# A feed-forward block's second norm and last scaling, moved into a later batch

## The chip, the cores and the metric

One core of one Trainium2 chip runs the kernel. The metric is the device time of one execution in microseconds (us), as the median of several runs. TensorE multiplies matrices, VectorE and ScalarE work on rows and read the matmul banks (PSUM), GpSimd (POOL in the rows) does small elementwise work, and SP issues nearly all DMAs. Each engine works through its own list of instructions in order and waits on semaphores.

## The reference

Eight sequences of 256 tokens with 128 features pass four attentions (16 heads of 8) and three feed-forward parts, all in float32. In outline (the two layers' names shortened):

```python
x = x + tanh(g_xattn[0]) * attention0(layernorm(x), ctx)
x = x + tanh(g_ffn[0]) * experts0(layernorm(x))            # 8 experts, the best one
# layer 1, a block in itself, on z = layernorm(x):
h = ln(z + self_attention(z)); h = ln(h + cross_attention(h, ctx))
h = ln(h + relu(h @ fc1_w + fc1_b) @ fc2_w + fc2_b)
x = x + tanh(g_xattn[1]) * h
# then
y = layernorm(x)
u = y + attention3(rmsnorm(y))                              # rotary, causal
x = x + tanh(g_ffn[1]) * (u + experts1(rmsnorm(u)))        # 4 experts, the best two
```

The change concerns the third line of the layer-1 block (`fc1`, `fc2`) with what follows it up to `rmsnorm(y)`.

## The kernel before

A batch is one sequence in one attention; there are 32, numbered 0 to 31: 8 of each attention. Batches 16 to 23 belong to the cross attention of layer 1 (512 keys, 16 slots a batch), 24 to 31 to the rotary attention (256 keys, 8 slots). In each slot TensorE computes the transposed scores (line 1671), ScalarE their exponentials (line 1109), and, for a batch ahead, scores for the maxima only: TensorE writes them into a score bank (lines 1636, 1644), VectorE takes the maximum out of it (lines 1303, 1308). There are three such banks in batches 16 to 23 and two in 24 to 31, so TensorE waits soon when VectorE is late. GpSimd splits each group's maxima into three bfloat16 parts ("maxsplit", lines 1033 to 1039); TensorE transposes these ("maxT", line 1720), ScalarE copies them and SP sends them into the query operand.

All engines run through one list of steps (`STEPS`), built in advance. `body(n)` lists a batch: its 16 positions are spread over its slots (one position a slot with 16 slots, two with 8), a position's steps are put between the slot's score units by `weave`, and steps that need a bank of the rest ("MISC") open a chunk of their own. Every engine takes from the list what is its own and skips the rest, so the order within a position holds for every engine and for SP's queue.

The feed-forward part of layer 1 works in four blocks of 512 tokens, two batches each, written by `ffn_items`. Block i starts in batch 19 + 2i (its first batch), goes on in the next (second) and ends in the one after (third). Its steps: `f.xload` and `f.load` load the operand and the residuals (SP), `f.h` and `f.down` are the two matrix products, `f.back` turns the result back and adds the residual (VectorE, line 1511), `f.stat` 0 takes statistics (lines 1215, 1218) whose reciprocal root GpSimd computes (lines 999 to 1007), `f.center` and `f.scale` finish the norm (lines 1231, 1237), `f.gate` adds it to the main path (line 1523), `f.stat` 1 and `f.again` are the second norm (line 1224), `f.stat` 2 and `f.rms` the root-mean-square norm (line 1244), `f.nT` turns it (TensorE line 1625, ScalarE line 1192). `f.store` 0, 1, 2 write the three results. `f.load` waits until the stores of the block before have landed; the loads of batches 24 to 31 wait for the third store, too.

The last stage's router follows from batch 27 on: `m1.xload` (line 844) waits until all stores of the four blocks have landed, `m1.gate` multiplies (line 1817), and `m1.choose` 0 to 4 pick two experts in small VectorE instructions. The experts themselves run after the last batch (lines 1827, 1834).

Of the kernel before, what the change touches and what calls it, by code (L numbers as in the profile page):

```python
# [15 lines left out]
B = 8  # L16
# [129 lines left out]
def ffn_items():  # L146

    it = {}

    def put(n, p, *steps):  # L150
        it.setdefault((n, p), []).extend(steps)

    for i in range(NBLK):
        n = 2 * B + 2 * i + 3
        put(n, 4, ("f.xload", i, None))
        put(n, 7, ("f.load", i, None))
        put(n, 9, ("f.h", i, 0))
        put(n, 10, ("f.h", i, 1))
        put(n + 1, 0, ("f.down", i, None))
        put(n + 1, 1, ("f.back", i, None))  # L160
        put(n + 1, 2, ("f.stat", i, 0))
        put(n + 1, 4, ("f.center", i, None))
        put(n + 1, 6, ("f.scale", i, None))
        put(n + 1, 8, ("f.gate", i, None))
        put(n + 1, 9, ("f.stat", i, 1))
        put(n + 1, 10, ("f.store", i, 0))
        put(n + 1, 12, ("f.again", i, None))
        put(n + 1, 14, ("f.stat", i, 2))
        put(n + 1, 15, ("f.store", i, 1))
        put(n + 2, 0, ("f.rms", i, None))  # L170
        put(n + 2, 3, ("f.nT", i, None))
        put(n + 2, 4, ("f.store", i, 2))
    for i in range(NBLK - 1):
        n = 3 * B + 2 * i + 3
        put(n, 5, ("m1.xload", i, None))
        if i < 2:
            put(n, 6, ("m1.load", i, None))
        put(n, 10, ("m1.gate", i, None))
        for k in range(5):
            put(n, 11 + k, ("m1.choose", i, k))  # L180
    return it


# [99 lines left out]


FFN_ITEMS = ffn_items()
TILES_AT = (24, 26)
MOE0_ITEMS = moe0_items()
# [1619 lines left out]
```

## Time and profile before

| | |
|---|---|
| median of 3 runs | 1184.67 us (1183.85 to 1188.4) |
| profiled execution | 1191.42 us, of which the span from first to last instruction is 1189.6 |
| TensorE busy | 1061.8 us, 89% |
| VectorE busy | 790.7 us, 66% |
| ScalarE busy | 621.3 us, 52% |
| GpSimd busy | 367.8 us, 31% |
| mean granted clock of TensorE | 0.94 of full |

Rows of a timeline give the start in us from the span's first instruction, the time that a run of equal instructions took, engine, line, operation, output<-input by the program's names, shapes and count, and in brackets how long the engine stood idle before it and what ended that. FB holds the feed-forward block's buffers, lf_ the statistics of its norms, mparts the split maxima, nmax the maxima, att_o the attention's context. A row of busy time by stretches gives the stretch, its length, the busy us of TensorE, its weight loads, VectorE, ScalarE and GpSimd (with instructions), the granted clock, and the DMA engines' share and rate. The granted clock is TensorE's: 1.0 is 2.4 GHz, 0.5 is 1.2 GHz, and a value between is a mean over a stretch with both.

### The profile page before, as it was taken

To read this page: it belongs to the slowest core of one execution; us is meant where nothing else is said; L and a number is where in the kernel's file an instruction comes from. 1 tells how busy PE (TensorE), PEld (TensorE's weight loads), DVE (VectorE), ACT (ScalarE), POOL (GpSimd) and SP (SyncE) were. 2 spreads that over 40 slices of the span, in tenths; PEclk is the share of its full clock that TensorE was granted. 3 is DMA by queue.
4 is the path that set the end of the run, shared out by engine and by line. 5 is a ranking of instruction groups with operands and counts; after the bars stand their busy time and mean duration, and the time that the engine had idled before them with its cause. 6 is when DMAs were issued, how large, how long until landed. Compare 5 with 4: busy or idle time off the path is not lost. (4 is left out here: it accounts for less than half of the span.)

```text
span 1189.6 us, 25293 instructions
## 1 busy us (share of the span) xinstructions
PE 1061.8 (89%) x8548; PEld 654.3 (55%) x8548; DVE 790.7 (66%) x1935; ACT 621.3 (52%) x1331; POOL 367.8 (31%) x982
## 2 busy tenths in 40 slices
PE   4999998899898797788899998997989889899998
PEld 1455554577554585444445554544557567666665
DVE  4688887734877425567688877869766767654443
ACT  1477764655664454455467775655635345543221
POOL 4333331321434322533433333413333435200000
PEclk9999996999996798878899999999988989999999
DMA  6656643654434572654655552543435355311000
GB/s 162 189 158 179 175 145 109 206 164 116 118 115 135 159 224 69 180 157 141 210 172 176 160 175 90 162 132 93 136 98 158 120 158 156 97 28 46 11 26 9
DMA packets 173174, 157.98 MB, mean 133 GB/s; under 512 B 13075, under 2 KB 146835, under 8 KB 172691
## 3 DMA queue, kind: packets, MB, share of 16 engines
q1 hardware_dynamic: 168854, 141.24, 40.1%
q0 software_dynamic: 4192, 15.12, 4.2%
q8 instruction: 70, 1.15, 0.4%
q14 instruction: 58, 0.48, 0.1%
HBM read 91.56 MB, written 66.85 MB: 133 GB/s over the span
## 5 line engine op out<-in xcount | busy, mean ns | idle before, releaser
L1109 ACT ACTIVATE prob<-ps 128x512 f32<-128x512 f32 (+1 forms) x768 | 399.9, 579 | 180.8 <-PE ps L1671 139.0
L1303 DVE TENSOR_REDUCE nmax<-ps 128x1 f32<-128x512 f32 x512 | 328.5, 683 | 78.0 <-PE ps L1636 76.4
L1671 PE MATMUL ps<-Qst,Kst 75*128 75x256 bf16 x1408 | 245.9, 286 | 11.9 <-DMA Qst<-mrow 7.8
L1636 PE MATMUL ps<-Kst,Qst 72*128 72x512 bf16 x512 | 200.3, 406 | 23.0 <-DVE nmax L1303 20.4
L1687 PE MATMUL av_ps<-prob,Vx 128*32 128x256 f32 (+1 forms) x3072 | 220.0, 404 | 0.6 <-ACT FB L1186 0.3
L1671 PEld LDWEIGHTS ps<-Qst,Kst 75*128 75x128 bf16 x1408 | 138.2, 102 | 79.0 <-ACT prob L1109 12.0
L1687 PEld LDWEIGHTS av_ps<-prob,Vx 128*32 128x32 f32 x3072 | 93.1, 115 | 67.7 <-issue 38.1
L1312 DVE TENSOR_REDUCE nmax<-ps 128x2 f32<-128x512 f32 x128 | 85.9, 686 | 53.0 <-PE ps L1650 52.3
L1033 POOL TENSOR_TENSOR mparts<-nmax,zeros 128x8 bf16<-128x8 f32 x122 | 25.0, 205 | 299.8 <-issue 292.9
L1113 ACT ACTIVATE OT<-av_ps 128x256 f32<-128x256 f32 x128 | 49.1, 384 | 119.1 <-PE av_ps L1687 118.6
L1636 PEld LDWEIGHTS ps<-Kst,Qst 72*128 72x128 bf16 x512 | 51.0, 100 | 104.8 <-DVE nmax L1303 51.6
L1308 DVE TENSOR_REDUCE nmax<-ps 128x2 f32<-128x512 f32 (+1 forms) x96 | 65.0, 684 | 39.8 <-PE ps L1646 38.6
L1199 ACT ACTIVATE prob<-ps 128x512 f32<-128x512 f32 x48 | 28.7, 597 | 87.1 <-PE ps L1827 87.1
L1650 PE MATMUL ps<-Kst,Qst 72*128 72x256 bf16 x256 | 56.4, 307 | 18.3 <-DVE nmax L1312 14.2
L1145 ACT ACTIVATE mrow<-ps 12x256 bf16<-12x256 bf16 x128 | 46.5, 363 | 29.0 <-PE ps L1720 27.1
L1644 PE MATMUL ps<-Kst,Qst 72*128 72x128 bf16 (+1 forms) x256 | 49.8, 259 | 6.3 <-DVE nmax L1308 6.1
L1587 DVE SCALAR_TENSOR_TENSOR FB<-ps,comb,FB 128x128 f32<-128x128 f32 x64 | 18.0, 344 | 53.8 <-PE ps L1834 53.8
L1834 PEld LDWEIGHTS ps<-wbig,prob 128*128 128x128 f32 x384 | 45.2, 192 | 9.4 <-issue 9.4
L1650 PEld LDWEIGHTS ps<-Kst,Qst 72*128 72x128 bf16 x256 | 21.1, 104 | 48.0 <-issue 22.8
L1174 ACT ACTIVATE m_hid<-ps,wbig 128x256 f32<-128x256 f32 x88 | 36.3, 470 | 21.3 <-PE ps L1772 21.2
L1504 DVE TENSOR_TENSOR FB<-ps,wbig 128x256 f32<-128x256 f32 x22 | 9.3, 424 | 57.0 <-PE ps L1781 57.0
L1834 PE MATMUL ps<-wbig,prob 128*128 128x128 f32 x384 | 45.6, 275 | 1.1 <-DVE prob L1580 1.1
(198 smaller groups left out, 1677.6 us busy)
## 6 DMA issues: line engine op xcount, KB each, us to landing
q_parts<-qp SPq DMA_DIRECT2D x96, 192.0 KB, 2.5
Qst<-q_parts SPq DMA_DIRECT2D x128, 144.0 KB
k_parts<-kp SPq DMA_DIRECT2D x46, 384.0 KB, 3.5
Kst<-k_parts SPq DMA_DIRECT2D x60, 288.0 KB
k_parts<-kp SPq DMA_DIRECT2D x48, 192.0 KB, 3.3
Kst<-k_parts SPq DMA_DIRECT2D x64, 144.0 KB
ctxT<-in_ctxT SPq DMA_DIRECT2D x16, 256.0 KB, 4.7
xs_rows<-in_blank SPq DMA_DIRECT2D x22, 128.0 KB, 3.8
```

The costliest lines, as they stand in the source:

```text
L1109: act.activation(prob[:, RING_AT[st] % RING, half * 512:half * 512 + w], bank(x)[:, 0:w], ACT.Exp).then_inc(drained(x), 1)
L1113: act.activation(OT[:, n % 2, arg[0], :], av_ps[:, 0:SQ], ACT.Copy).then_inc(av_drained, 1)
L1145: act.activation(mrow[:, arg % 2, :], bank(st)[0:PARTS * GH, :].bitcast(BF16)[:, 0:SQ], ACT.Copy) \
L1303: ve.tensor_reduce(nmax[:, g, u, h % GH:h % GH + 1], bank(st), AX.X, ALU.max, negate=True).then_inc(drained(st), 1)
L1308: ve.tensor_reduce(dst, bank(st).rearrange("p (h k) -> p h k", h=2 if k else GH), AX.X, ALU.max, negate=True).then_inc(drained(st), 1)
L1312: ve.tensor_reduce(nmax[:, g, :, h % GH:h % GH + 1], bank(st).rearrange("p (t k) -> p t k", t=QT), AX.X, ALU.max, negate=True).then_inc(dr ...
L1636: last = pe.matmul(bank(st), Qst[0:ROWS, par, s, u * P:u * P + P], Ks[0:ROWS, par, s, :], start=True, stop=True)
L1644: pe.matmul(o, Qst[0:ROWS, par, h, t * P:t * P + P], Ks[0:ROWS, par, h, 0:w], start=True, stop=False)
L1650: last = pe.matmul(bank(st)[:, t * SQ:t * SQ + SQ], Qst[0:ROWS, par, h, t * P:t * P + P], Ks[0:ROWS, par, h, 0:SQ], start=True, stop=True)
L1671: last = pe.matmul(o, Ks[0:KROWS, par, h, t * P:t * P + P], Qst[0:KROWS, par, h, :], start=True, stop=not a.rope)
L1687: last = pe.matmul(av_ps[VW * hh:VW * hh + VW, SQ - w:SQ], Vx[:, par, t, h, :], prob[:, place, off * SQ:off * SQ + w], start=(t == 0), sto ...
L1834: last = pe.matmul(bank(st)[:, x * D:x * D + D], tokens, w2_1[:, arg, t, :], start=t == 0, stop=t == T1 - 1)
```

## The change

In `ffn_items` the positions of one block's steps change; no step is added or dropped, and every instruction stays as it was. The second norm (`f.again`), the last statistics (`f.stat` 2) and the second and third store move from the second batch into the third, and `f.rms` and `f.nT` go later within it; the steps that stay in the second batch slide by one or two positions. The residuals' load stands at position 10 of the first batch, not 7. The router's first load, gate and choices follow the third store in batch 27; for its later blocks the gate and choices stand one position earlier.

```diff
         put(n, 4, ("f.xload", i, None))
-        put(n, 7, ("f.load", i, None))
+        put(n, 10, ("f.load", i, None))
         put(n, 9, ("f.h", i, 0))
         put(n, 10, ("f.h", i, 1))
         put(n + 1, 0, ("f.down", i, None))
         put(n + 1, 1, ("f.back", i, None))
-        put(n + 1, 2, ("f.stat", i, 0))
-        put(n + 1, 4, ("f.center", i, None))
-        put(n + 1, 6, ("f.scale", i, None))
-        put(n + 1, 8, ("f.gate", i, None))
-        put(n + 1, 9, ("f.stat", i, 1))
-        put(n + 1, 10, ("f.store", i, 0))
-        put(n + 1, 12, ("f.again", i, None))
-        put(n + 1, 14, ("f.stat", i, 2))
-        put(n + 1, 15, ("f.store", i, 1))
-        put(n + 2, 0, ("f.rms", i, None))
-        put(n + 2, 3, ("f.nT", i, None))
-        put(n + 2, 4, ("f.store", i, 2))
+        put(n + 1, 3, ("f.stat", i, 0))
+        put(n + 1, 5, ("f.center", i, None))
+        put(n + 1, 7, ("f.scale", i, None))
+        put(n + 1, 9, ("f.gate", i, None))
+        put(n + 1, 11, ("f.stat", i, 1))
+        put(n + 1, 12, ("f.store", i, 0))
+        put(n + 2, 0, ("f.again", i, None))
+        put(n + 2, 2, ("f.stat", i, 2))
+        put(n + 2, 3, ("f.store", i, 1))
+        put(n + 2, 4, ("f.rms", i, None))
+        put(n + 2, 7, ("f.nT", i, None))
+        put(n + 2, 8, ("f.store", i, 2))
     for i in range(NBLK - 1):
-        n = 3 * B + 2 * i + 3
-        put(n, 5, ("m1.xload", i, None))
+        n, p = 3 * B + 2 * i + 3, 9 if i == 0 else 5
+        put(n, p, ("m1.xload", i, None))
         if i < 2:
-            put(n, 6, ("m1.load", i, None))
-        put(n, 10, ("m1.gate", i, None))
-        for k in range(5):
-            put(n, 11 + k, ("m1.choose", i, k))
+            put(n, p + 1, ("m1.load", i, None))
+        for k, st in enumerate([("m1.gate", i, None)] + [("m1.choose", i, k) for k in range(5)]):
+            put(n + (p + 4 + k) // 16, (p + 4 + k) % 16, st)
```

Here `n` is the block's first batch, 19 + 2i. By the weave, the third batch's `f.stat` 2 stands behind the query split and ahead of the maxima's split in GpSimd's order; in batches 24 and 26 `f.scale` stands behind the second context step, not ahead of it.

## Rows read from the trace of the kernel before

**Rows 1.** The page, first part: busy us (share of the span), instructions.

```profile
PE 1061.8 (89%) x8548; PEld 654.3 (55%) x8548; DVE 790.7 (66%) x1935; ACT 621.3 (52%) x1331; POOL 367.8 (31%) x982
```

**Rows 2.** Busy time by stretches (stretch, length, engines' busy us), batches 18, 22.

```profile
657.40:685.50 28.10, 27.18 (x257) 15.21 (x255) 24.32 (x50) 20.82 (x43) 10.31 (x31) 1.00 0.52 156
...
791.30:832.60 41.30, 33.05 (x271) 18.00 (x271) 34.15 (x92) 21.09 (x43) 11.51 (x30) 1.00 0.33 97
```

**Rows 3.** Timeline of VectorE, 743 to 760.

```profile
743.98 0.87 DVE L1215 BATCH_NORM_STATS2 lf_stats<-FB 128x6 f32<-128x128 f32 x4
744.92 0.38 DVE L1218 BATCH_NORM_AGGREGATE lf_mv<-lf_stats 128x2 f32<-128x6 f32 x4
...
750.68 1.10 DVE L1224 TENSOR_SCALAR FB<-FB,lf_mv,lf_rstd 128x128 f32<-128x128 f32 x4
...
758.59 1.13 DVE L1244 SCALAR_TENSOR_TENSOR FB<-FB,lf_rstd,vecs 128x128 f32<-128x128 f32 x4
```

**Rows 4.** Busy time by stretches: last four slots of batches 18, 20 and 22.

```profile
679.00:685.50 6.50, 6.29 (x62) 3.36 (x62) 6.17 (x12) 5.09 (x11) 1.52 (x8) 1.00 0.51 139
750.40:757.60 7.20, 6.34 (x62) 3.22 (x60) 6.94 (x22) 5.10 (x11) 0.92 (x4) 1.00 0.16 49
823.90:832.60 8.70, 6.84 (x63) 3.41 (x61) 8.44 (x25) 5.35 (x11) 1.72 (x8) 1.00 0.25 75
```

**Rows 5.** Timeline of GpSimd, batches 21, 23 and 27: four rows.

```profile
765.99 0.20 POOL L1039 TENSOR_TENSOR mparts<-mres,mparts 128x8 bf16<-128x8 f32 x1
...
842.42 0.20 POOL L1039 TENSOR_TENSOR mparts<-mres,mparts 128x8 bf16<-128x8 f32 x1
...
950.24 0.20 POOL L999 TENSOR_TENSOR lf_rin<-lf_mv 128x4 f32<-128x4 f32 x1 [1.73 <-DVE lf_mv L1218]
...
951.08 1.01 POOL L1007 TENSOR_TENSOR lf_rstd<-lf_rin,nhalf 128x4 f32<-128x4 f32 x1
```

**Rows 6.** Timeline of TensorE, batches 21 and 23.

```profile
762.80 0.66 PE L1625 MATMUL ps<-ident,FB 128*128 128x128 f32 x4
...
767.12 0.28 PE L1720 MATMUL ps<-identb,mparts 128*12 128x128 bf16 x2
...
843.01 0.28 PE L1720 MATMUL ps<-identb,mparts 128*12 128x128 bf16 x2
```

**Rows 7.** Timeline of TensorE, batches 24 and 26.

```profile
891.19 0.40 PE L1644 MATMUL ps<-Kst,Qst 72*128 72x256 bf16 x1 [2.88 <-DVE nmax L1308]
...
939.56 0.41 PE L1625 MATMUL ps<-ident,att_o 128*128 128x128 f32 x2 [2.56 <-DVE att_o L1389]
```

**Rows 8.** Busy time by stretches: slots 0 to 3 of batches 25 and 27.

```profile
898.80:909.50 10.70, 10.70 (x125) 8.38 (x124) 8.06 (x20) 5.47 (x14) 5.56 (x16) 0.97 0.51 155
949.80:960.90 11.10, 10.34 (x123) 7.94 (x121) 9.23 (x25) 5.32 (x13) 6.66 (x19) 1.00 0.46 148
```

**Rows 9.** Timelines of SP (DMA issues) and TensorE, batch 27.

```profile
957.65 0.41 SPq L835 DMA_DIRECT2D feat_att<-FB  x1
...
962.12 0.33 SPq L844 DMA_DIRECT2D FB<-feat_moe  x1
...
967.20 1.28 PE L1817 MATMUL ps<-gw,FB 128*128 128x4 f32 x8 [2.36 <-DMA FB<-feat_moe]
```

**Rows 10.** Timelines of SP and VectorE: the residuals' load and its first reader.

```profile
772.06 0.39 SPq L824 DMA_DIRECT2D FB<-rows_y  x1
...
798.46 0.69 DVE L1511 TENSOR_TENSOR FB<-ps,FB 128x512 f32<-128x512 f32 x1
```

**Rows 11.** Busy time by stretches: TensorE at less than its full clock.

```profile
744.00:748.00 4.00, 4.00 (x19) 2.75 (x17) 3.83 (x17) 1.67 (x4) 1.21 (x2) 0.50 0.89 281
892.00:900.00 8.00, 7.96 (x60) 5.37 (x60) 6.40 (x24) 3.06 (x7) 2.40 (x8) 0.53 0.36 110
...
970.00:974.00 4.00, 4.00 (x29) 3.31 (x27) 2.37 (x10) 2.00 (x5) 0.79 (x4) 0.50 0.36 112
```

**Rows 12.** Timeline of VectorE, batch 22.

```profile
806.95 1.96 DVE L1231 SCALAR_TENSOR_TENSOR FB<-FB,lf_mv,vecs 128x128 f32<-128x128 f32 x4
```

## The prediction

> **What bounds the kernel now.** I read the page's busy shares first: TensorE is busy for 89% of the span [rows 1], so time is lost or won mainly by what holds TensorE up. The page's chain of waits covers the last 11% of the span alone (the experts at the end), so the middle has to be read by stretches. I cut the timeline at the first score exponential of every batch and asked for the engines' busy time. A batch of the third attention without feed-forward work (batch 18) takes 28.1 us, with VectorE busy for 24.3; batch 22, which carries the second batch of a block, takes 41.3, with VectorE busy for 34.2 and TensorE for only 33.1 [rows 2]. So VectorE sets the pace of batches 20 and 22, and the third batch of each block (21, 23) has some VectorE time free. In batches 24 to 27 the same VectorE work stands beside shorter attention batches.
>
> **What moves on VectorE.** Per block, the second norm (four instructions, 1.10 us) and the last statistics (0.87 + 0.38 us and some 0.1 us between) leave the second batch, 2.4 us in all [rows 3]. The last scaling, 1.13 us [rows 3], stays in the third batch but goes from position 0 to 4, and the norm takes its old place. So the third batch gains about 2.4 us of VectorE work, and the second loses as much. Four blocks: nothing is removed from VectorE, it is dealt out anew. The rest of the second batch (first statistics, centring, scaling, gating) slides by one or two positions with the same sum.
>
> **Gains.** The last four slots of an undisturbed batch take 6.5 us; those of batch 20 take 7.2 and those of batch 22 take 8.7, with VectorE busy for 8.44 [rows 4]. Batch 22 is VectorE-bound there, so I take 2.1 of its 2.2 us excess (between 1.0 and 2.4, the work that leaves). Its earlier slots keep their VectorE sum, so nothing comes there. In batch 20 the excess is 0.7; before that, 744 to 748, TensorE works for all 4 us at half clock [rows 11], and the wait behind residual and gating that precedes it is broken up when the gating moves one position back. Had the clock held, those 4 us would be 2; I take 1.3 of these, so 2.0 for batch 20 (between 0.7 and 2.7). In batch 26 TensorE waits 2.56 us for the context that stands behind the block's scaling [rows 7]; now the scaling stands behind the context, so the wait falls by about the price of four such instructions, 1.1 us (0 to 2.6). In batch 24 the largest wait, 2.88 us [rows 7], comes from residual, gating, statistics and centring in one run on VectorE in front of a score maximum; all four still stand there, in another order, and behind it TensorE is busy at half clock without a break [rows 11]. I take nothing there. Sum of gains: 2.1 + 2.0 + 1.1 = 5.2 us.
>
> **Losses: GpSimd's queue.** The last statistics have a second half on GpSimd, the reciprocal root with three small operations and a power, from 950.24 to 952.09 [rows 5]: 1.85 us. In the new order it stands in slot 2 of batches 21 and 23, ahead of the split of a score maximum whose transpose TensorE wants in slot 5; GpSimd has just finished a query split and is back to back. In batch 21 that split ended at 766.19 and the transpose ran at 767.12 [rows 5, 6]; 1.85 us later is 768.04, so it comes 0.9 us late. Besides, the block's own transposes of 0.6 us, which stood before it [rows 6], have moved behind it: 1.5 us. In batch 23 the split ended at 842.62 and the transpose ran at 843.01 [rows 5, 6]: 844.47, 1.5 late, and 0.6: 2.1 us. Both lie between 0.5 (if GpSimd comes to the chain sooner) and 3.0 (if VectorE comes late too). The key split and its store queue behind the same chain, but the store is issued at position 10 and is needed only in the next batch.
>
> **Losses: batches 25 and 27.** Here score banks are two, not three. In 25 VectorE is free for 2.6 of 10.7 us in slots 0 to 3, in 27 for 1.9 of 11.1 [rows 8]; the added work is 2.4 us plus drains, some 2.65. So 27 overruns by at least 0.8, and the scaling must wait for the 1.85 us chain behind a query split: I take 1.5 (0 to 2.65). For 25 the work fits, but not the chain; between 0 and 1.85 I take 0.9.
>
> **Losses: the router of the last stage.** Its first operand can't be loaded before the last block's third store has landed. Store issued at 957.65, load at 962.12, gate at 967.20 after a wait of 2.36 us [rows 9]: 9.55 us from store to gate. Transposes and store go back by four positions, the gate by three; a position of batch 27 takes 11.1/8 = 1.4 us [rows 8]. The wait grows by about that; I take 1.2 (minus 2.0, if the store lands 2 us sooner, to plus 3.0). The same wait holds SP, with two residual loads and a quarter of the next batch's operands behind it; those are needed a batch later. The later gates and choices move up by a position or so: the work is the same, and I take nothing. At most one of them would meet a wait like the 2.36 us [rows 9], and there a wait for a maximum row behind it would shrink.
>
> **Loads and stores on SP.** The residuals' load goes from position 7 to 10, behind the third store, whose landing it waits for; behind it in SP stand operand loads for the next batch. It was issued at 772.06 and its first reader ran at 798.46 [rows 10]: 26 us. Three positions, at most 41.3/16 = 2.6 us each [rows 2], leave 18. Hidden; if that cover were gone, the reader would wait for a whole transfer. The first two stores move behind loads that nobody hurries for: nothing.
>
> **The sum.** Losses 1.5 + 2.1 + 0.9 + 1.5 + 1.2 = 7.2, less gains of 5.2: plus 2.0 us on the profiled execution, whose own time is 1191.42 us (span 1189.6). That is 1193.4, or 1.0017 of it. The median of the runs shown is 1184.67; the same ratio gives **1186.7 us**. I forecast no change that can be told: 0.5%, or 5.9 us, is about what a measurement of this kernel can tell.
>
> **A rule against this change.** The last scaling took 1.13 us at its old place, where GpSimd had little to do [rows 3, 5]; four instructions of the same form took 1.96 us in batch 22, beside a running split on GpSimd [rows 12], and its new place is beside the key split. The Trainium skill says the same of the two engines: in GPSIMD Engine Reference, section 8 (Key points), GpSimd shares its SBUF interfaces with VectorE and contends with VectorE instructions that have two SBUF inputs, as this one has. The trace's 1.96 against 1.13 agrees with it.
>
> **Rivals.**
> - *The clock falls in third batches (slower).* In batch 20 TensorE was at half clock from 744 to 748 [rows 11], after VectorE had held it up. My losses put new waits into slot 5 of 21 and 23 and slot 3 of 25. If the clock falls there, each costs what it cost in batch 20: 4 us of work that would take 2. Three places: plus 6.0, in all plus 8.0, so 1192.6. It decides from the point where the granted clock of 769 to 775, 845 to 850 or 910 to 915 leaves full speed. For it: the waits; against it: batch 22 has 8 us of waits and keeps its clock [rows 2].
> - *The clock holds from 24 on (faster).* At 892 to 900 TensorE is busy for 7.96 us at 0.53, which would be 4.2 at full clock; at 970 to 974 4.0 would be 2.0 [rows 11]. If earlier starts and broken-up runs keep the clock up, that is minus 5.8, in all minus 3.8: 1180.9. With the lower ends of the gate and the third batches it reaches 1178. Against it: the run of 2.88 us in front of it remains.
> - *Scaling beside GpSimd.* If the 0.83 us more [rows 3, 12] falls on the path in 25 and 27 (in 21 and 23 it hides under the wait for the transpose), the sum is plus 3.7: 1188.3.
> - *It doesn't do what it says:* batch 20 and 22 stay as long, because something else than VectorE ends last in their tails. Then gains are 1.1 and the sum is plus 6.1: 1190.7.
>
> **How the numbers follow.** Forecast 0.50, the clock falling 0.17, holding 0.18, scaling beside GpSimd 0.08, nothing gained 0.07. The range takes in both clock rivals with the bounds of the terms: 1178 to 1195. Faster by over 0.5% (below 1178.7) needs the holding clock and the low ends of the losses: 0.16. Slower by over 0.5% (above 1190.6) takes the falling clock, half of the last rival and the forecast's upper edge: 0.23. Within: 0.61.
>
> **What would show it.** Right: batch 20 and 22 shorter by about 2 us each, and 21 and 23 longer by about 1.5 and 2, with TensorE waiting in slot 5 for the split of the maximum; the wait of batch 26 for the context near 1.4; the first gate of the last stage waiting for its load for 3 us or more. Wrong: no such wait in 21 and 23; a third batch as short as before; a granted clock that differs from before by more than a few us of half speed in one direction.

## The result, and the profile after

| | median, us | ratio to before (95% interval) |
|---|---|---|
| before, 10 runs beside it | 1183.77 (1178.33 to 1194.7) | |
| changed kernel, 10 runs | 1200.61 (1192.87 to 1207.64) | 1.0134 (1.0095 to 1.0174) |
| predicted | 1186.7 (1178 to 1195) | 1.0017 |

The changed kernel is slower by 16.8 us of median; the forecast was no change that can be told, and the time lies outside the range. The sum of 2.0 us was too small by 14 to 15. The page's first part answers to [rows 1] and tells nothing of it:

```profile
PE 1058.2 (89%) x8548; PEld 651.4 (55%) x8548; DVE 791.6 (66%) x1935; ACT 619.6 (52%) x1331; POOL 367.0 (31%) x982
```

The spans of the two profiled executions hide it, too: 1189.6 and 1192.1 us. So I cut both at the first score exponential of batch 16, ahead of all that the change touches. Busy time by stretches (columns as in [rows 2]), kernel before:

```profile
38.00:601.80 563.80, 499.28 (x3960) 308.66 (x3959) 370.16 (x891) 317.67 (x691) 195.15 (x476) 0.90 0.51 154
601.80:1189.60 587.80, 541.53 (x4548) 338.84 (x4546) 400.16 (x1004) 297.94 (x628) 158.24 (x466) 0.97 0.37 109
```

The same view, changed kernel; behind its two stretches, slots 4 to 11 and 12 to 15 of batch 20 and of batch 22, and slots 0 to 3 of 25 and 27, as in [rows 4, 8]:

```profile
37.40:589.00 551.60, 491.31 (x3960) 304.43 (x3959) 370.39 (x892) 316.87 (x691) 195.58 (x478) 0.92 0.52 157
589.00:1192.10 603.10, 545.92 (x4548) 340.16 (x4546) 401.19 (x1004) 297.07 (x628) 157.33 (x466) 0.96 0.36 106
...
716.30:733.90 17.60, 15.08 (x136) 8.38 (x133) 16.59 (x40) 10.64 (x21) 8.35 (x21) 1.00 0.43 131
733.90:747.10 13.20, 11.06 (x63) 5.12 (x62) 8.51 (x22) 5.50 (x12) 2.79 (x10) 0.61 0.36 102
793.50:813.00 19.50, 15.32 (x138) 8.66 (x135) 18.16 (x49) 10.09 (x21) 7.03 (x19) 1.00 0.36 105
813.00:821.60 8.60, 6.45 (x63) 3.42 (x62) 8.11 (x22) 5.13 (x12) 2.76 (x10) 1.00 0.20 55
...
890.30:902.40 12.10, 10.54 (x124) 8.07 (x122) 10.62 (x33) 5.24 (x13) 7.43 (x20) 1.00 0.58 165
941.70:953.80 12.10, 10.54 (x124) 8.07 (x122) 10.71 (x33) 5.25 (x13) 7.43 (x20) 1.00 0.54 168
```

Ahead of batch 16 both run the same steps, yet the profiled execution of before took 12.2 us longer there, at a clock of 0.90 against 0.92. From batch 16 on the changed kernel takes 15.3 us longer (603.10 against 587.80), which agrees with the medians. TensorE is busy for 4.4 us more of that; 10.9 us is waiting. Those of TensorE's waits that the argument goes by, from the changed kernel's timeline:

```profile
734.58 0.39 PE L1635 MATMUL ps<-Kst,Qst 72*128 72x512 bf16 x1 [0.54 <-DVE nmax L1302]
736.57 0.61 PE L1635 MATMUL ps<-Kst,Qst 72*128 72x512 bf16 x1 [1.60 <-DVE nmax L1302]
...
756.95 0.27 PE L1719 MATMUL ps<-identb,mparts 128*12 128x128 bf16 x2 [1.28 <-POOL mparts L1038]
...
829.50 0.39 PE L1635 MATMUL ps<-Kst,Qst 72*128 72x512 bf16 x1 [1.09 <-DVE nmax L1302]
...
833.15 0.27 PE L1719 MATMUL ps<-identb,mparts 128*12 128x128 bf16 x2 [1.52 <-POOL mparts L1038]
...
883.04 0.38 PE L1643 MATMUL ps<-Kst,Qst 72*128 72x256 bf16 x1 [3.91 <-DVE nmax L1307]
...
901.25 0.66 PE L1624 MATMUL ps<-ident,FB 128*128 128x128 f32 x4 [1.56 <-DVE att_o L1388]
...
930.87 0.65 PE L1624 MATMUL ps<-ident,att_o 128*128 128x128 f32 x2 [1.13 <-DVE att_o L1388]
...
963.17 1.84 PE L1816 MATMUL ps<-gw,FB 128*128 128x4 f32 x8 [4.02 <-DMA FB<-feat_moe]
...
1004.40 1.03 PE L1816 MATMUL ps<-gw,FB 128*128 128x4 f32 x8 [1.95 <-DMA FB<-feat_moe]
...
1017.79 0.28 PE L1643 MATMUL ps<-Kst,Qst 72*128 72x256 bf16 x1 [2.50 <-DVE nmax L1307]
...
1053.35 0.28 PE L1670 MATMUL ps<-Qst,Kst 75*128 75x256 bf16 x1 [1.80 <-ACT prob L1108]
```

Read from the top: slot 12 of batch 20, two waits for a maximum, 2.15 us together; the split maxima in slot 5 of 21; in 23 a maximum in slot 4 and the split maxima in slot 5; the maximum in 24, which was 2.88 in [rows 7]; the context in 25; the context in 26, which was 2.56 in [rows 7]; the first gate, 2.36 in [rows 9]; the second gate, in batch 29; a maximum in slot 0 of batch 30; a probability in batch 31. Summed by stages, with the kernels of the next section, in us from the first score exponential of a stage's first batch to that of the next stage's (the fourth ends with the last score exponential, "behind" is the rest). Each row is one execution:

| kernel | 20–23 | 24–26 | 27–28 | 29–31 | behind |
|---|---|---|---|---|---|
| before | 148.5 | 83.4 | 47.2 | 56.2 | 136.4 |
| changed | 153.2 | 83.3 | 49.9 | 62.9 | 137.7 |
| 1 gates set back | 156.6 | 83.0 | 50.8 | 55.2 | 138.0 |
| 2 gates alone | 148.4 | 84.0 | 46.3 | 60.4 | 137.7 |
| 3 blocks 0, 1 alone | 157.6 | 83.3 | 48.6 | 57.5 | 138.9 |
| 4 blocks 2, 3 alone | 148.1 | 84.2 | 50.5 | 57.8 | 139.0 |
| 5 statistics apart | 151.5 | 80.6 | 51.0 | 63.4 | 137.7 |
| 6 tail alone | 150.6 | 84.4 | 47.0 | 55.9 | 136.4 |
| 7 router apart | 150.2 | 83.4 | 51.6 | 55.5 | 136.4 |
| 8 both | 154.6 | 80.6 | 50.9 | 54.2 | 137.4 |
| 9 late tail, two blocks | 145.6 | 83.8 | 46.0 | 56.8 | 137.7 |
| 10 late tail, three blocks | 147.1 | 87.9 | 47.3 | 56.1 | 137.7 |
| 11 scaling alone | 152.4 | 83.0 | 47.0 | 55.7 | 136.4 |
| 12 late tail, one earlier | 146.1 | 83.9 | 45.6 | 56.8 | 137.6 |

### The profile page after: what moved, and what is told of

The parts are those of the page before. It is cut to its first block and busy times, and to the rows that moved or that the text cites. A ratio compares the mean times of both kernels' runs of the same rounds, so it can differ in the third digit from the quotient of the medians.

```text
span 1192.1 us, 25293 instructions
## 1 busy us (share of the span) xinstructions
PE 1058.2 (89%) x8548; PEld 651.4 (55%) x8548; DVE 791.6 (66%) x1935; ACT 619.6 (52%) x1331; POOL 367.0 (31%) x982
## 3 DMA queue, kind: packets, MB, share of 16 engines
q8 instruction: 69, 1.13, 0.4%
## 5 line engine op out<-in xcount | busy, mean ns | idle before, releaser
L1670 PEld LDWEIGHTS ps<-Qst,Kst 75*128 75x128 bf16 x1408 | 137.4, 102 | 74.3 <-ACT prob L1108 13.7
L1635 PEld LDWEIGHTS ps<-Kst,Qst 72*128 72x128 bf16 x512 | 50.6, 99 | 104.8 <-DVE nmax L1302 51.9
L1719 PE MATMUL ps<-identb,mparts 128*12 128x128 bf16 x256 | 36.3, 225 | 12.5 <-POOL mparts L1038 9.2
L1833 PE MATMUL ps<-wbig,prob 128*128 128x128 f32 x384 | 45.6, 275 | 1.1 <-DVE prob L1579 1.1
```

Of the source, the lines that this page charges most:

```text
L1635: last = pe.matmul(bank(st), Qst[0:ROWS, par, s, u * P:u * P + P], Ks[0:ROWS, par, s, :], start=True, stop=True)
L1670: last = pe.matmul(o, Ks[0:KROWS, par, h, t * P:t * P + P], Qst[0:KROWS, par, h, :], start=True, stop=not a.rope)
L1833: last = pe.matmul(bank(st)[:, x * D:x * D + D], tokens, w2_1[:, arg, t, :], start=t == 0, stop=t == T1 - 1)
```

## The experiments

A ratio is to the kernel before, run beside. Kernels 5 and 7 ran once each, for the profile (1201.20 and 1192.18 us), and have no ratio.

**1 and 2: the gates of router blocks 1 and 2, undone and alone.** Against the changed kernel, then the same loop against the kernel before:

```diff
-        n, p = 3 * B + 2 * i + 3, 9 if i == 0 else 5
+        n, p, g = 3 * B + 2 * i + 3, 9 if i == 0 else 5, 13 if i == 0 else 10
...
-            put(n + (p + 4 + k) // 16, (p + 4 + k) % 16, st)
+            put(n + (g + k) // 16, (g + k) % 16, st)
```

```diff
-        n = 3 * B + 2 * i + 3
+        n, p, g = 3 * B + 2 * i + 3, 5 if i == 0 else 5, 10 if i == 0 else 9
...
```

> The changed kernel with one part undone: the gates and choices of the last stage's router blocks 1 and 2 stand at position 10 and behind it again, as before the change; block 0's stay late and the feed-forward block's norms stay moved. Theory T (the loss is a sum of local parts: gates of blocks 1 and 2 about 8 us in batches 29 to 31 and behind them, blocks 0 and 1 about 4.7 in batches 20 to 23, blocks 2 and 3 with the late first gate about 2.7 in batches 24 to 28): 8 us shorter than the changed kernel, 1.006 to 1.007 of the kernel before; batches 30 and 31 back near 18.7 and 14.4 us, and batches 20 to 27 as in the changed kernel. Rival R (the clock decides, the place of the edit doesn't): batches 20 to 27 differ from the changed kernel's too, and the time is anywhere from 1.000 to 1.015. Rival G (the late first gate of block 0 is what costs): still 1.011 or more.

Measured: 1.0053 (1.0011 to 1.0094).

> The kernel before with only this part of the change: the gates and choices of the last stage's router blocks 1 and 2 one position earlier (9 and behind it). Nothing of the feed-forward block moves, nor block 0's gate. Theory T: 8 us longer than the kernel before, 1.0067; batches 30 and 31 about 3 us longer each, with TensorE waiting in slot 0 of batch 30 for a maximum behind a run of three choices. Rival R (clock decides): between 0.995 and 1.010 with the difference spread over other batches. Rival G (the late first gate): 1.000.

Measured: 1.0018 (0.9976 to 1.0059), which doesn't tell it from nothing, and less than the 1.0067 expected. The traces are sharper: batches 29 to 31 take 62.9 us with the early gates and 55.2 with them set back; alone they take 60.4, against 56.2 before. Over all rows of the table, these batches take 60.4 to 63.4 us in the three kernels with the early gates (changed, 2, 5) and 54.2 to 57.8 in the eleven others. So in these executions the step costs 4 us by itself and 7.7 together with the late first gate. Most of it falls in batches 30 and 31, 3.3 and 2.9 us more in the changed kernel than before, against 0.4 in 29. Where it goes in batch 30 is on VectorE's timeline of the changed kernel, ahead of TensorE's wait at 1017.79:

```profile
1012.52 0.47 DVE L1377 COPY Vx<-ps 128x128 f32<-128x128 f32 x2
1013.09 0.17 DVE L1269 TENSOR_REDUCE mx<-lg 128x4 f32<-128x16 f32 x1
1013.34 0.17 DVE L1271 TENSOR_TENSOR lg<-lg,mx 128x16 f32<-128x16 f32 x1
...
1016.93 0.17 DVE L1573 TENSOR_TENSOR comb<-lg,mn 128x16 f32<-128x16 f32 x1
1017.04 1.99 DVE L1307 TENSOR_REDUCE nmax<-ps 128x4 f32<-128x512 f32 x3
```

Sixteen instructions of 0.17 to 0.19 us each, 4.0 us with the time between them, stand in one run ahead of the next maximum: TensorE fills its two banks and waits. With the gates set back a maximum stands in the run, behind 14 instructions, and TensorE still waits 1.71 us in slot 0 of batch 30. The kernel before has the same order and no such wait. There TensorE was itself late, by a wait of 2.28 us for a maximum row in slot 5 of batch 29 and a clock of 0.74 behind it, from 1016.2 to 1021.6; that this is why, no run shows.

**3 and 4: the feed-forward steps, by blocks.** In both, the changed positions stand under a condition on the block, the old ones under `else`; 4 has the late first gate as well:

```diff
+        if i < 2:
...
+            put(n + 2, 0, ("f.again", i, None))
+            put(n + 2, 2, ("f.stat", i, 2))
...
+        else:
```

> The kernel before with the feed-forward part of the change on blocks 0 and 1 alone (batches 20 to 23); blocks 2 and 3, the router's loads, gates and choices as before. Theory T: 4.7 us longer, 1.004: batch 20 about 2 longer, 21 about 1.2 longer, 22 about 1.7 shorter, 23 about 3 longer, and no more than 1 us of difference from batch 24 on. Rival R: the difference goes on behind batch 24. My prediction's own sum for these four batches was minus 0.5 us, so 0.9995.

Measured: 1.0050 (1.0013 to 1.0086), as expected; the prediction's own sum for this part, 0.9995, lies outside.

> The kernel before with the feed-forward part of the change on blocks 2 and 3 alone (batches 24 to 27) and with the late first operand and gate of router block 0, which they need; blocks 0 and 1 and the gates of router blocks 1 and 2 as before. Theory T: 2.7 us longer, 1.0023: batch 24 and 26 up to 0.9 shorter, 25, 27 and 28 each 1.3 to 1.4 longer, batches 29 to 31 as before. Rival G (the late first gate is what costs): 8 us or more longer, 1.007 and above. My prediction's own sum for this part was plus 2.5 us, 1.0021.

Measured: 1.0003 (0.9967 to 1.0040). By the medians, what isn't the gates' comes mostly from blocks 0 and 1, then, though the two intervals overlap. The excesses of 2, 3 and 4 over 1 add to 0.0071 with an interval of some ±0.0066 (the root of the squares), the whole change has 0.0134: they neither prove nor break the sum of local parts. By stages each loss appears where its edit is: 4.2 us more in 29 to 31 with the gates alone, 9.1 in 20 to 23 with blocks 0 and 1, 3.3 in 27 and 28 with blocks 2 and 3. But single executions also differ by 1 to 3 us in stages that an edit doesn't reach (behind, 138.9 in kernel 3), so the parts don't add up to the whole. Kernel 3 also shows a loss that the changed kernel's own profile doesn't have. Its busy time by stretches, batch 22, slots 4 to 11 and 12 to 15:

```profile
801.10:820.60 19.50, 15.31 (x137) 8.65 (x135) 18.16 (x49) 10.08 (x21) 7.03 (x19) 1.00 0.35 102
820.60:833.60 13.00, 10.85 (x63) 5.15 (x62) 8.53 (x22) 5.52 (x12) 2.79 (x10) 0.61 0.21 61
```

The changed kernel has the same steps and the same wait of 2.15 us in slot 12. Here slots 12 to 15 take 13.0 us instead of 8.6: the clock fell, to a mean of 0.61. Of the four profiled kernels with these steps in batch 22 (changed, 1, 3, 7) two took 39.7 us and two 44.1; in batch 20 two took 42.0 and two 39.1. That is 40.5 and 41.9 on average, and 39.3 and 41.6 in the three with the old steps (before, 2, 4).

**5: two statistics put elsewhere.** Against the changed kernel:

```diff
-        put(n + 1, 11, ("f.stat", i, 1))
+        put(n + 1, 13, ("f.stat", i, 1))
...
-        put(n + 2, 2, ("f.stat", i, 2))
+        put(n + 2, 3, ("f.stat", i, 2))
...
-        put(n + 2, 4, ("f.rms", i, None))
+        put(n + 2, 5, ("f.rms", i, None))
```

The first two stores move with them, to 14 and 4.

> The changed kernel with two steps of every block a little later: the second statistics at position 13 of the second batch instead of 11 (they stood there behind the next batch's value projection, 2.1 us of VectorE work in one run ahead of a score maximum), and the last statistics at position 3 of the third batch instead of 2, scaling at 5 instead of 4 (so that GpSimd splits the score maximum before it starts on the reciprocal root). Theory V (a run of VectorE work that no score maximum breaks makes TensorE wait some 2.1 us in slot 12, and behind that wait the clock falls): that wait shrinks to about 0.9 us in batches 20 and 22; no fall of the clock in batch 22, which takes 39 to 40 us instead of 39.7 without and 44.1 with a fall; batch 20 takes 39 to 40 us instead of 41.9. Theory G (GpSimd's chain ahead of the split): batch 21 takes 33.3 to 33.6 us instead of 34.83, batch 23 about 34 to 35 instead of 36.72. Rival: the work only moves the wait by a slot, and the lengths stay at 41.9, 34.8, 39.7 or 44.1, and 36.7. Batches 28 to 31 as in the changed kernel, 22.0, 23.6, 22.0 and 17.4, apart from the clock.

Batches 20 to 23: 37.95, 36.85, 39.90, 36.78 us. In the changed kernel VectorE's timeline has this ahead of slot 12's maximum:

```profile
733.06 0.87 DVE L1380 TENSOR_TENSOR Vx<-ps,vecs 128x128 f32<-128x128 f32 x4
733.85 0.68 DVE L1302 TENSOR_REDUCE nmax<-ps 128x1 f32<-128x512 f32 x1
734.62 0.87 DVE L1214 BATCH_NORM_STATS2 lf_stats<-FB 128x6 f32<-128x128 f32 x4
735.56 0.38 DVE L1217 BATCH_NORM_AGGREGATE lf_mv<-lf_stats 128x2 f32<-128x6 f32 x4
735.86 2.45 DVE L1302 TENSOR_REDUCE nmax<-ps 128x1 f32<-128x512 f32 x4
```

With the second statistics two positions on, the wait falls from 2.15 to 0.55 us in both batches; part comes back in slot 15 (1.29 and 1.49 us). Theory V holds for the wait. Behind it the clock stayed up, but that is one execution. Theory G has the wait right and the gain wrong: the wait for the split maxima in slot 5 of batch 21 is gone, but the batch is longer than ever.

**6: the named steps alone, behind the split.** Against the kernel before: blocks 0 to 2 as in 5, with the second batch up to its first store as before and the residuals' load at 10; block 3 and the router as before.

```diff
+        if i < 3:
...
+            put(n + 1, 9, ("f.stat", i, 1))
+            put(n + 1, 10, ("f.store", i, 0))
+            put(n + 2, 0, ("f.again", i, None))
+            put(n + 2, 3, ("f.stat", i, 2))
+            put(n + 2, 4, ("f.store", i, 1))
+            put(n + 2, 5, ("f.rms", i, None))
```

> The kernel before with only the named steps of blocks 0 to 2 moved: second norm, last statistics (position 3, behind the split of the maximum) and last scaling (5) in the third batch, the residuals' load behind them; the second batch up to its first store keeps its positions, and block 3 and the whole router stay as before. If the loss comes from the regrouped second batch, from GpSimd's chain ahead of the split and from the router, as I hold, none of the three is in here: batch 22 takes 39.2 us (before 41.4), batch 20 39.0 (before 39.7), 21 and 23 33.3 to 34.5 (before 33.6 and 33.8), 24 and 25 within 1 us; in all 2 to 4 us shorter than the kernel before, 0.997 to 0.998. Rival (any third batch that takes 2.4 us of VectorE work more loses it there, wherever it stands): 21 and 23 at 34.8 and 36.7, in all 2 to 4 us longer, 1.003.

Measured: 1.0048 (1.0016 to 1.0079); batches 20 to 23 take 37.23, 36.65, 39.92 and 36.78 us. The second batches gain 3.9 us (2.9 expected); the third lose as the rival says, 21 more than its number. Batch 25, at 23.92, misses its 1 us too. Why is in the timelines of batch 21. VectorE:

```profile
762.44 2.43 DVE L1257 SCALAR_TENSOR_TENSOR FB<-FB,lf_rstd,vecs 128x128 f32<-128x128 f32 x4 [0.34 <-POOL lf_rstd L1020]
```

GpSimd at that time:

```profile
762.36 0.40 POOL L1001 CAST kp<-qk 128x256 bf16<-128x256 f32 x1
762.84 0.68 POOL L1003 TENSOR_TENSOR qk<-qk,kp 128x256 f32<-128x256 f32 x1
```

And TensorE behind it:

```profile
765.53 0.39 PE L1649 MATMUL ps<-Kst,Qst 72*128 72x512 bf16 x1 [1.30 <-DVE nmax L1316]
766.84 0.66 PE L1638 MATMUL ps<-ident,OT 128*128 128x128 f32 x4 [0.92 <-DVE att_o L1402]
```

The scaling, 1.13 us in [rows 3], takes 2.43 beside the key split. TensorE waits 2.2 us in slot 7, and the clock falls behind that (0.79 in the slot).

**7 and 8: the router dealt out otherwise; both edits.** Against the changed kernel:

```diff
-        for k, st in enumerate([("m1.gate", i, None)] + [("m1.choose", i, k) for k in range(5)]):
-            put(n + (p + 4 + k) // 16, (p + 4 + k) % 16, st)
+        at = ((15, 16, 17, 18, 19, 20), (10, 11, 12, 14, 17, 19), (10, 11, 12, 13, 14, 15))[i]
+        for k, st in enumerate([("m1.gate", i, None)] + [("m1.choose", i, k) for k in range(5)]):
+            put(n + at[k] // 16, at[k] % 16, st)
```

> The changed kernel with the router of the last stage dealt out otherwise: block 0's gate at position 15 instead of 13, so that its load is covered by one more slot; block 1's gate back at 10, its last three choices at 14, 17 and 19, so that score maxima stand between them; block 2's gate and choices back at 10 and behind it. Theory T (the router's part of the loss is the wait for the load and the unbroken run of choices): the wait of the first gate falls from 4.0 us to about 1 in slot 7 of batch 27, and batch 27 with 28 takes 47 us instead of 49.9; TensorE's wait in slot 0 of batch 30 falls from 2.5 us (1.7 with the gates alone set back) to under 1; batches 29, 30 and 31 take about 21, 19 and 14.5 us instead of 23.6, 22.0 and 17.4. Rival: the choices delay whatever stands beside them; 28 and 30 grow by what 27 and 29 lose. Batches 20 to 26 as in the changed kernel (41.9, 34.8, 39.7 or 44.1 by the clock, 36.7).

Batches 29 to 31: 22.09, 19.00 and 14.44 us, and TensorE has no wait above 0.25 us in slot 0 of batch 30: with score maxima between the choices a wait of 0.88 us in slot 2 is all that is left of the run. Block 0's later gate gained nothing; TensorE's timeline:

```profile
968.44 1.03 PE L1817 MATMUL ps<-gw,FB 128*128 128x4 f32 x8 [0.15 <-DMA FB<-feat_moe]
971.49 0.39 PE L1671 MATMUL ps<-Qst,Kst 75*128 75x256 bf16 x1 [2.02 <-DMA Qst<-mrow]
```

The wait for the load is gone (4.02 to 0.15), a wait of 2.02 us for a maximum row stands behind it, and batches 27 and 28 take 51.6 us against 49.9. There the rival's numbers came.

> The changed kernel with both edits: the statistics apart from the long runs in the feed-forward blocks, and the router dealt out as in the kernel with the router apart. If the two are separate parts of the loss, their gains add: 5 to 8 us from batches 20 to 27 and 6 to 9 from 27 to 31, so 1184 to 1188 us, 0.998 to 1.003 of the kernel before. Rival (the loss is the clock's, and falls elsewhere if it doesn't fall here): 1.007 and above.

Measured: 1.0064 (1.0030 to 1.0098), worse than the 0.998 to 1.003 expected, if less than the rival's 1.007. The router's part is gone (54.2 us in 29 to 31), that of the blocks is not: 154.6 us in 20 to 23. In batch 21 the scaling takes 2.42 us, as in 5 and 6, and in batch 22, where kernel 5 kept its full clock, the clock falls in slots 7 and 15 (41.33 us against 39.90).

**11: the scaling alone beside the key split.** Against the kernel before, blocks 0 and 1 (transposes at 7, third store at 8, residuals' load at 10):

```diff
-            put(n + 2, 0, ("f.rms", i, None))
+            put(n + 2, 5, ("f.rms", i, None))
```

> The kernel before with one step of blocks 0 and 1 moved: the last scaling from position 0 of the third batch, where GpSimd has little to do, to position 5, beside the key split (transposes at 7, third store at 8, residuals' load at 10). No work is added to the third batch. Theory S (the two engines slow each other): the four instructions take 2.4 us instead of 1.13 in batch 21 and 1.8 in batch 23, TensorE waits in slot 7 for a score maximum, and batches 21 and 23 take 1 to 3 us more than 33.62 and 33.79. Rival (what costs in the third batch is the 2.4 us of work that came over from the second): 21 and 23 as before, within 0.5 us.

Measured: 1.0041 (1.0012 to 1.0070), with no instruction added to any batch. Batch 21 takes 36.59 us (before 33.62), 23 takes 35.67 (33.79). VectorE's timeline in batch 21:

```profile
768.04 2.27 DVE L1257 SCALAR_TENSOR_TENSOR FB<-FB,lf_rstd,vecs 128x128 f32<-128x128 f32 x4
```

GpSimd's key split at that time:

```profile
767.88 0.67 POOL L1003 TENSOR_TENSOR qk<-qk,kp 128x256 f32<-128x256 f32 x1
...
769.09 0.67 POOL L1007 TENSOR_TENSOR kp<-qk,kp 128x256 bf16<-128x256 f32 x1
```

Theory S holds: with no work added, the later place costs 3.0 and 1.9 us. In batch 21 that is a wait of 1.3 us in slot 7 and half clock behind it.

**9, 10 and 12: the tail where GpSimd is idle.** Against the kernel before, 9 for blocks 0 and 1, 10 for 0 to 2; 12 has 7, 9 and 10 in place of 8, 10 and 11, and the residuals' load stands at 12:

```diff
+            put(n + 2, 0, ("f.again", i, None))
+            put(n + 2, 8, ("f.stat", i, 2))
...
+            put(n + 2, 10, ("f.rms", i, None))
+            put(n + 2, 11, ("f.nT", i, None))
```

> The kernel before with the second norm, last statistics and last scaling of blocks 0 and 1 alone moved into the third batch, but not to its positions 0, 2 and 4: the norm at 0, the statistics at 8 and the scaling at 10, where GpSimd has done with the key split (in the kernel before it is idle from 773 to 775 and from 776 to 782 us in batch 21), the transposes and third store at 11. All else as before. Theory S (what the third batch loses is lost to GpSimd's queue: the chain of the reciprocal root ahead of the split of a maximum, or the scaling beside the key split, 2.4 us instead of 1.1): no wait in slots 5 and 7, batch 21 takes 33 to 33.6 us (before 33.62), batch 23 33.5 to 34 (before 33.79), batch 20 37 to 39 and 22 39.9 (before 39.68 and 41.37); in all 2 to 4 us shorter than the kernel before, 0.997 to 0.998. Rival (VectorE has no time to spare in the third batch, wherever the work stands): 21 and 23 longer by 2 us or more each, 1.003.

Measured: 1.0017 (0.9986 to 1.0048); the gain of 0.997 to 0.998 that was expected isn't seen. Batches 20 to 23 take 37.22, 33.65, 39.89 and 34.83 us, 2.9 less than before in sum. The scaling in batch 21 on VectorE's timeline:

```profile
770.92 1.13 DVE L1257 SCALAR_TENSOR_TENSOR FB<-FB,lf_rstd,vecs 128x128 f32<-128x128 f32 x4
```

GpSimd around it:

```profile
767.52 1.01 POOL L1020 TENSOR_TENSOR lf_rstd<-lf_rin,nhalf 128x4 f32<-128x4 f32 x1
772.78 0.20 POOL L1046 TENSOR_TENSOR mparts<-nmax,zeros 128x8 bf16<-128x8 f32 x1 [4.25 <-issue]
```

Here it takes 1.13 us again, and the waits in slots 5 and 7 of batch 21 are gone though the batch holds the same added work as in 6. So the 2.4 us of VectorE work is not what batch 21 loses; its neighbours are. Batch 23 still takes 1.0 us more than before, with a wait of 1.62 us for a maximum row in slot 15.

> The same for blocks 0, 1 and 2. Theory S: batches 20 to 23 as with two blocks; batch 24 as in the kernel with the tail alone moved, 32.0 us (before 32.42), or shorter where the clock doesn't fall; batch 25 within 0.7 us of before (22.62) instead of 23.9. In all 2 to 4 us shorter than the kernel before, 0.997 to 0.998. Rival: batch 25 takes 23.9 us again, with the statistics and the scaling in its second half, and the sum is no better than zero.

Measured: 1.0036 (1.0000 to 1.0071). Batch 25 takes 26.24 us, worse than the rival's 23.9: in a batch with half the slots the same place costs a wait of 3.7 us for a maximum row in the last slot. Batch 21, with the steps of kernel 9, takes 35.23 us here, with a stretch of half clock in slot 13.

> The kernel with the tails of blocks 0 and 1 at the late positions, with each of the late steps one position earlier (statistics 7, scaling 9, transposes and third store 10). There batch 23 lost 0.69 us in slot 12, where the copy of the block's transposes stood ahead of a probability on ScalarE, and 1.62 us in slot 15 for the maximum row that the next batch's query waits for. Theory S: with the transposes a position earlier both waits shrink; batch 23 takes 33.3 to 34.2 us instead of 34.83, batch 21 33 to 34, batches 20 and 22 as there (37.2 and 39.9); the whole is 2 to 4 us shorter than the kernel before, 0.997 to 0.998. Rival: the statistics at 7 stand between the context of the batch before and a score maximum and hold up TensorE in slot 7 or 8 of batches 21 and 23 by up to 1.3 us, and nothing is gained.

Measured: 1.0003 (0.9967 to 1.0039). Batch 23 takes 33.37 us as expected; batch 21 takes 35.56, with a wait of 1.52 us for the value projection ahead of the transposes. No version beat the kernel before by what the runs can tell.

## Why the prediction was wrong

Summed by its own stages, against the changed kernel's profile: 20 to 23, −0.5 forecast, +4.7 found (+6.1 as the mean of the kernels with these steps); 24 to 26, −0.2 and 0.0; 27 and 28, +2.7 and +2.7; 29 to 31 and behind, 0 and +7.9.

- **"The later gates and choices move up by a position or so: the work is the same, and I take nothing."** This step failed, with more than half of the miss. The work is the same and stands elsewhere: the choices stand in a run of 4.0 us with no maximum between (2.50 us of waiting), and the exponential of block 2's choice waits on ScalarE ahead of a probability (1.80 us for TensorE). Behind both the clock falls to half. The gate of batch 29 did what the prediction allowed one of them: it waits 1.95 us for its load, the wait of 2.28 us for a maximum row behind it is gone, and the batch grows by 0.4 only. Kernels 1 and 7 take the loss in 29 to 31 back.
- **Batch 20, minus 2.0.** Failed: plus 2.3. The wait ahead of the fall was broken up as forecast, and slots 4 to 11 run at full clock in 17.6 us; but a wait of 2.15 us stands in slot 12, and slots 12 to 15 take 13.2 us at 0.61, where [rows 4] has 7.2 without a fall. The fall moved; I had taken it as gone. Part of the 2.3 is chance: over the four kernels with these steps the batch has grown by 1.2 on average, which is a loss all the same. Its centring, too, slid beside the key split and doubled, 1.15 us before and 2.29 behind the change, with waits of 0.58 and 0.93 us of TensorE behind it in slot 7 (VectorE's timelines, before, then changed):

```profile
730.32 1.15 DVE L1231 SCALAR_TENSOR_TENSOR FB<-FB,lf_mv,vecs 128x128 f32<-128x128 f32 x4
```

```profile
719.21 2.29 DVE L1230 SCALAR_TENSOR_TENSOR FB<-FB,lf_mv,vecs 128x128 f32<-128x128 f32 x4
```

- **Batch 22, minus 2.1 out of its tail.** The size came (−1.7), the place didn't: the tail takes 8.60 us against 8.70. Of the 2.4 us that left it, 1.25 came back, because the second statistics slid by two positions into it; slots 4 to 11 gained what the tail didn't (19.5 us, 21.1 before), with a wait of 1.45 us in slot 9 down to 0.58. The sentence that the steps there slide "with the same sum" is the one that fell; the rival that something else ends last in these tails, at 0.07, had that right, though not that the earlier slots would pay. And its clock isn't safe: see kernel 3.
- **GpSimd's chain in 21 and 23, plus 1.5 and 2.1.** Right in mechanism and place: TensorE waits 1.28 and 1.52 us in slot 5 for the split; 1.2 and 2.9 found. GpSimd's timeline of the changed kernel, batch 21, from the statistics to the split maxima:

```profile
753.98 0.20 POOL L998 TENSOR_TENSOR lf_rin<-lf_mv 128x4 f32<-128x4 f32 x1
...
754.81 1.01 POOL L1006 TENSOR_TENSOR lf_rstd<-lf_rin,nhalf 128x4 f32<-128x4 f32 x1
755.78 0.20 POOL L1032 TENSOR_TENSOR mparts<-nmax,zeros 128x8 bf16<-128x8 f32 x1
...
756.60 0.20 POOL L1038 TENSOR_TENSOR mparts<-mres,mparts 128x8 bf16<-128x8 f32 x1
```

  What batch 23 has beyond it is a wait of 1.09 us in slot 4 for a maximum behind the statistics on VectorE, which only the upper bound allowed for, and the next point.
- **Scaling beside GpSimd.** I had this as a rival of 0.08, in 25 and 27. There it took 1.14 us, though GpSimd was busy with its small operations for 0.92 of them; in batch 23 it took 1.76, with a wait of 0.72 us of TensorE behind it (VectorE's timeline, changed kernel):

```profile
832.59 1.76 DVE L1243 SCALAR_TENSOR_TENSOR FB<-FB,lf_rstd,vecs 128x128 f32<-128x128 f32 x4
```

  Wrong place, and near the price: 0.63 us more, 0.83 in the rival. Beside the whole key split it is more: 2.42 and 2.43 us in batch 21 of kernels 5 and 6, which is why the repair by position failed there, and 2.27 in 11, against 1.13 away from the split in 9. The Trainium skill says in GPSIMD Engine Reference, section 8 (Key points), that GpSimd contends with VectorE instructions that have two SBUF inputs. Kernels 6, 9 and 11 agree, as the scaling has two. So does the counterpart in the traces: the statistics, with one input, take 0.87 us beside GpSimd's query split as they do elsewhere. VectorE, then GpSimd in kernel 6:

```profile
835.82 0.87 DVE L1228 BATCH_NORM_STATS2 lf_stats<-FB 128x6 f32<-128x128 f32 x4
```

```profile
835.76 0.67 POOL L1003 TENSOR_TENSOR qk<-qk,qp 128x256 f32<-128x256 f32 x1
836.50 0.40 POOL L1005 CAST qp<-qk 128x256 bf16<-128x256 f32 x1
```

- **Batches 24 to 27, the first gate, the loads.** That 24 to 26 came out at 0.0 is in part luck. Batch 24, where nothing was taken, has a longer wait for its maximum, 3.91 us against 2.88, but only 6.8 us at half clock against 13.7, and ends 0.5 us shorter. Batch 26 lost 0.9 us (1.1 forecast), its wait fell to 1.13 (1.4 forecast); 25 and 27 grew by 1.3 and 1.4 (0.9 and 1.5). The first gate waits 4.02 us. That 27 and 28 together grew by the 2.7 forecast is no proof of the mechanism: kernel 7 took the gate's wait away and gained nothing. What holds these two batches is left open. The residuals' load stayed hidden: no wait of VectorE for it appears.
- **The clock in third batches,** a rival of 0.17, didn't come in the changed kernel; the clock fell in batch 20 and behind the choices instead. In kernels 5, 6, 8 and 11 it did fall in batch 21, in slot 7 behind the slow scaling and not in slot 5.
- **The clock holding from 24 on,** a rival of 0.18, didn't come either: the fall in 24 is half as long, that at the first gate as long as before, and 29 to 31 have more of them.

## What to carry to other kernels

A step that slides by one position is a changed step: price it at its new place, by what stands ahead of the next result that somebody waits for, and not by the engine's sum; even instructions of 0.17 us made a wait of 2.5 where sixteen stood in one run. When a wait or a fall of the clock goes away, look for what was hidden behind it before you book the gain. Before you move an elementwise VectorE step, look at what GpSimd does at that moment.

## What was not expected of the hardware

With the clock up, a slot that no edit changes mostly repeats to 0.02 us from kernel to kernel; the same wait of 2.15 us was followed by half clock in one execution and not in another, 13.0 against 8.6 us for the same four slots. So one profile shows the waits of a change well, and its clock only as one draw. The scaling doubled, from 1.13 to 2.27 and 2.43 us, beside a key split (128x256) that GpSimd ran on other data, and stayed at 1.14 beside GpSimd's 128x8 operations.
